# Two-layer graph network on one core: the third stage gates the pair two ahead, with four buffers for gated rows

### What does this kernel compute?

```python
def _L1_gnn_ref(node_h, edge_h, dist, src, dst, W_node, b_node, W_edge, b_edge, W_dist, b_dist, W_comb):
    node_proj = node_h @ W_node + b_node
    m1 = node_proj[src] * (dist @ W_dist + b_dist)
    m2 = edge_h @ W_edge + b_edge
    m = jnp.tanh(jnp.concatenate([m1, m2], axis=1) @ W_comb)
    h = jax.ops.segment_sum(m, dst, num_segments=N_NODES)
    h = h / jnp.linalg.norm(h, axis=1, keepdims=True)
    return h
```

### What was edited?

The product of the gate gets four buffers in place of two. In step v VectorE now gates pair v+2 in place of v+1; pair 1 is gated ahead of the loop as pair 0 was. The gate's wait for a free buffer (`turned`) moves from two pairs back to four pairs back. The lists of TensorE, ScalarE, GpSimd and SyncE keep their order.

```diff
--- before.py
+++ after.py
@@ -1644,6 +1644,8 @@
     acc = k.nodes[:, :, 0:D]
 
     HELD = TURN
+
+    GATED = 4
     SUMS = 4
     MSGS = 4
     THIRDS = MSG_RING // TURN
@@ -1658,7 +1660,7 @@
         node = room.take(TE, [HELD, 2, HID])
         parts = room.take(P, [HELD, 2, D + HID])
         msg = room.take(TE, [MSG_RING, 2 * D])
-        gated = small.take(TE, [2, 2, HID])
+        gated = small.take(TE, [GATED, 2, HID])
         gated_t = small.take(HID, [2, 2, TE])
         z = small.take(TE, [2, 2 * D])
         onehot = small.take(TE, [MSGS, 2, P])
@@ -1760,7 +1762,7 @@
 
                 at_least(pe, turned_out, v - 1)
                 for n in range(2):
-                    last = pe.transpose(ps_t[s % 2][:, n, :], gated[:, s % 2, n, :], k.ident[0:TE, 0:TE])
+                    last = pe.transpose(ps_t[s % 2][:, n, :], gated[:, s % GATED, n, :], k.ident[0:TE, 0:TE])
                 last.then_inc(turned, 1)
 
             def combine(v, s):
@@ -1810,8 +1812,8 @@
                 r = s % HELD
                 dve.wait_ge(node_in[r], 32 * it + 32)
                 dve.wait_ge(parts_in[r], 16 * it + 16)
-                at_least(dve, turned, v - 1)
-                dve.tensor_tensor(gated[:, s % 2, :, :], node[:, r, :, :], parts[0:TE, r, :, D:D + HID],
+                at_least(dve, turned, v + 1 - GATED)
+                dve.tensor_tensor(gated[:, s % GATED, :, :], node[:, r, :, :], parts[0:TE, r, :, D:D + HID],
                                   ALU.mult).then_inc(gated_ready, 1)
 
             def add_part(v, s):
@@ -1838,8 +1840,8 @@
                 before = step_list(dve, regs, k.node_tile_before, it, NT)
                 for s in range(TURN):
                     v = TURN * it + s
-                    if still(v + 1, PAIRS):
-                        gate(v + 1, s + 1, it + (s + 1) // TURN)
+                    if still(v + 2, PAIRS):
+                        gate(v + 2, s + 2, it + (s + 2) // TURN)
                     if still(v, PAIRS):
                         add_part(v, s)
                     place(v, s)
@@ -1848,6 +1850,7 @@
 
             link(dve.memset(acc[:, :, 0:HID], 0.0))
             gate(0, 0, 0)
+            gate(1, 1, 0)
             rolled_turns(dve, body)
             before = step_list(dve, regs[0:SUM_LAG], k.node_tile_before, STEPS // LIST, NT)
             for v in range(STEPS - SUM_LAG, STEPS):
```

### What does the profiler show before the change?

One profiled execution on the slowest core, in us unless ns is written; L12 is line 12 of the kernel. 1 busy time (PEld: TensorE's weight loads), 2 busy tenths in 40 slices (PEclk: granted clock), 3 DMA queues, 4 the chain that ended last, 5 costly groups with the idle time before them and its releaser, 6 DMA issues. The chain is left out here.

```text
span 1653.2 us, 31051 instructions
## 1 busy us (share of the span) xinstructions
PE 1246.2 (75%) x7674; PEld 937.3 (57%) x7675; DVE 931.5 (56%) x2251; ACT 500.2 (30%) x1106; POOL 1027.0 (62%) x1068
## 2 busy tenths in 40 slices
PE   3591299998888865399989998657777777777774
PEld 2490277776667754277777776445444444444443
DVE  8898466665556544344444443844555555555557
ACT  2770033333333220133333333042222222222221
POOL 6277777777777067777777777127555555655620
PEclk9795599999999976699999999968999999999997
DMA  7634388887777243488888887035565555666631
GB/s 199 188 100 113 92 238 246 253 243 220 227 222 230 75 99 95 128 248 234 236 240 239 234 244 221 26 122 163 164 170 163 168 165 164 168 164 165 167 84 63
DMA packets 243637, 288.36 MB, mean 174 GB/s; under 512 B 77978, under 2 KB 216967, under 8 KB 242831
## 3 DMA queue, kind: packets, MB, share of 16 engines
q1 hardware_dynamic: 187017, 177.16, 33.8%
q0 software_dynamic: 43648, 105.59, 26.1%
q10 hardware_dynamic: 12906, 4.81, 1.4%
HBM read 212.99 MB, written 74.79 MB: 174 GB/s over the span
## 5 line engine op out<-in xcount | busy, mean ns | idle before, releaser
L1717 POOL DMA_INDIRECT ring<-node_dram,tile_src x314 | 296.5, 944 | 250.9 <-DVE work L1814 132.1
L1500 PE MATMUL bank<-ring,work 128*128 x1408 | 385.9, 399 | 43.7 <-issue 24.2
L255 POOL DMA_INDIRECT ring<-atable_dram,tile_src x314 | 312.0, 993 | 125.9 <-issue 89.6
L255 POOL DMA_INDIRECT ring<-btable_dram,tile_src x314 | 303.8, 967 | 99.1 <-issue 91.7
L1500 PEld LDWEIGHTS bank<-ring,work 128*128 128x128 f32 x1408 | 244.1, 192 | 108.4 <-issue 85.4
L1436 ACT ACTIVATE work<-bank 128x384 f32<-128x384 f32 x313 | 153.5, 490 | 436.3 <-PE bank L1479 431.9
L1523 DVE TENSOR_TENSOR nodes<-bank,nodes 128x260 f32 (+1 forms) x352 | 149.3, 424 | 230.6 <-PE bank L1500 228.6
L1820 DVE TENSOR_TENSOR work<-bank,ring 128x512 f32<-128x512 f32 x157 | 108.5, 691 | 225.0 <-PE bank L1770 198.1
L1781 PE MATMUL bank<-ring,work 128*128 x704 | 195.1, 404 | 42.4 <-ACT ring L1733 42.4
L1478 PE MATMUL bank<-w_edge_comb,work 128*128 128x256 f32 x626 | 188.8, 382 | 0.0
L1781 PEld LDWEIGHTS bank<-ring,work 128*128 128x128 f32 x704 | 121.8, 190 | 115.5 <-issue 105.1
(11 more groups left out here) (236 smaller groups left out, 1527.6 us busy)
## 6 DMA issues: line engine op xcount, KB each, us to landing
ring<-parts_dram SPq DMA_DIRECT2D x157, 384.0 KB, 3.5
parts_dram<-work SPq DMA_DIRECT2D x156, 384.0 KB
x_nodes<-in_edge_attr_dram SPq DMA_DIRECT2D x40, 256.0 KB
hot<-in_edge_attr_dram SPq DMA_DIRECT2D x38, 256.0 KB
x_nodes<-in_edge_attr_dram SPq DMA_DIRECT2D x40, 128.0 KB
ring<-atable_dram,tile_src POOLq DMA_INDIRECT x314, 3.6
ring<-btable_dram,tile_src POOLq DMA_INDIRECT x314, 3.5
ring<-node_dram,tile_src POOLq DMA_INDIRECT x314
```

What stands on the lines that cost most here:

```text
L255: pool.indirect_dma_start(self.ring[:, t % (2 * RING), :], None, table_dram, bass.IndirectOffsetOnAxis(ap=k.tile_src[:, t:t + 1], axis=0)) ...
L1500: last = pe.matmul(ps[b], onehot[:, s % MSGS, n, :], pair[:, n * cols:(n + 1) * cols], start=n == 0, stop=n == 1)
L1717: pool.indirect_dma_start(node[:, q % HELD, n, :], None, table_dram, bass.IndirectOffsetOnAxis(ap=k.tile_src[:, t:t + 1], axis=0)).then_in ...
```

### How fast was the old version?

| | |
|---|---|
| time, median of 3 runs | 1652.9 us (1649.13 to 1653.45) |
| the profiled execution: its time, its span | 1654.9 us, 1653.2 us |
| third stage's 157 gates, first to last start | 1111.9 to 1608.9 us |
| span of the whole kernel: PE, DVE, ACT, POOL busy | 1246.2, 931.5, 500.2, 1027.0 us |
| third stage: POOL gathers (314) | 296.5 us, 944 ns each |
| third stage: `add_part` (157), `combine` matmuls (628), `scatter` matmuls (704) | 691, 385, 404 ns each |

### What was predicted before the run?

A PE and DVE loop was taken to set the third stage's 3.15 us a pair; falling to between 2.68 and 2.83, with 0.40 expected, 157 x 0.40 = 63 us gained, gives 1590 us, likely 1572 to 1618.

### What happened to the run time?

The edit saved 5.8% of the run time.

The kernel now takes 1555.05 us (median of 4 runs, 1553.67 to 1556.71) against 1652.09 us before: a ratio of 0.9415 with a 95% interval of 0.9398 to 0.9433, or 97 us.

The account below looks back on a forecast made before the run.

Parts of the forecast that it names:

- a loop of TensorE and VectorE bounds the stage, and that the gate's lead opens it: Third stage: a loop between PE and DVE sets the pace, 3.15 us a pair; the change takes the gate out.
- a loop of TensorE and ScalarE remains and sets the new pace: Third stage: a second loop, of PE and ACT, stays: transpose, copy, tanh, scatter, next transpose; 2.83 us.
- The size of that loop, "1.70 us from the transpose to the scatter and 1.13 us of scatter: 2.83 us": Third stage, PE and ACT loop: 1.70 us to the scatter plus 1.13 us of scatter, 2.83 us a pair.
- The 0.47 us a pair of recorded wait as the most that could be gained: Third stage: PE waited for the gate 95 times, 45.0 us; gaining all 0.47 us gives 2.68 us a pair.
- a short gap ahead of the transposes and the register loads at each turn of eight would stay: Third stage: both stay, so the expected gain is 0.40 us a pair, 157 x 0.40 = 63 us.
- A slower kernel, given a chance of 0.03: Whole kernel: slower with chance 0.03, beside 0.93 for faster by over 0.3% and 0.04 for within 0.3%.
- GpSimd at 60% has room: Third stage: POOL, busy 59.78 us in 100 us, has room for the faster pace.

### Why was the prediction right about the loop and wrong about its size?

The main cause of the measured 97 us (63 were forecast): before, VectorE gated the next pair (multiplied its gathered rows) only after two operations of the step before, place (the one-hot matrix) and add (the sum into the nodes' rows). TensorE's transposes waited for that gate, and VectorE's next add_part, which adds the stored part to the result of TensorE's combine, waited for the combine behind the transposes in TensorE's list. The change takes the gate out of this loop, and a typical step, which is one pair, falls from 3.08 to 2.44 us.

*That a loop of TensorE and VectorE bounds the stage, and that the gate's lead opens it: right.* TensorE's wait for the gate, 45.0 us in 300 us in the middle of the stage before, is gone from the same stretch after. Four buffers with the gate left one pair ahead took 1651.18 us, as before the change; two buffers with the gate two pairs ahead took 1554.62 us, as after it. With two buffers and the gate merely moved ahead of place and add, directly behind add_part, the kernel took 1556.56 us.

*That a loop of TensorE and ScalarE remains and sets the new pace: right.* ScalarE went from 0% to 7% of the chain of waits, and VectorE from 11% to 1%. When the transposes were made to wait until the scatter ahead of them had completed, which starts them some 0.26 us later, the kernel took 1595.00 us: 40 us more, or 0.25 us for each of 157 pairs, so the delay comes back nearly in full.

*The size of that loop, "1.70 us from the transpose to the scatter and 1.13 us of scatter: 2.83 us": wrong.* This is the step that failed. The forecast put a pair between this sum and 2.68 us (3.15 us less all of the recorded wait), at 0.40 us less than before; the mean pair fell to 2.56 us. The loop measured 2.44 us in a typical step, for three reasons. First, the step that was read came soon after the end of a turn of eight (the engines' lists run in turns of eight steps, with register loads between them); in a typical one the way from transposes to scatter was 1.52 us (1409.82 to 1411.34 us), which takes off 0.18 us. Second, 1.13 us reaches to the modelled end of the last scatter matmul, but after the change the transposes, whose input is ready, start before it, 0.97 us after the scatter's start: another 0.16 us. Third, with their weights loaded ahead they release the copy after 0.41 in place of 0.47 us: 0.06 us. The runs show this by degrees: the copy started 0.41 us behind the transposes where the load began 0.22 us ahead of them (the changed kernel) or 0.08 us (the gate directly behind add_part), 0.44 us where it began 0.03 us ahead (the wait for the scatter added, in a typical step: 1405.57 to 1406.01 us), and 0.47 us where it began 0.01 us ahead (the kernel before). Together 2.83 - 0.40 = 2.43 us, as measured within the rounding.

The trace also shows how early the weights come: after the change the transposes' weight load starts at 1416.14 us, inside the scatter that runs to 1416.52 us, while before it began at 1409.81 us, right after the gate (1409.35 + 0.41 = 1409.76 us). Whether TensorE really worked on both in the 0.16 us no run here shows, as the scatter's end is modelled.

*The 0.47 us a pair of recorded wait as the most that could be gained: wrong for the same reason.* The stage, from the first start of the transposes to the last, went from 497.0 to 401.9 us, 95.1 us over 156 steps, or 0.61 us a pair. In the trace TensorE's idle time is counted from the modelled end of the work before it (1409.82 - 0.43 = 1409.39 us, where the scatter's 1408.26 + 1.12 us end) and does not hold the overlap that the waiting prevented; the weight load's idle time in the same step, 0.83 us in place of 0.43 us, hinted at more.

*That a short gap ahead of the transposes and the register loads at each turn of eight would stay: half right.* In a typical step the gap is gone, as the transposes start before the scatter's modelled end. The ends of the turns cost more than before: a whole turn took 25.38 us before (its transposes from 1397.38 to 1422.76 us) and 20.53 us after (1401.36 to 1421.89 us), some 0.7 and 1.0 us more than eight typical steps. With these, the mean pair after is 2.56 us.

*A slower kernel, given a chance of 0.03: did not happen.* Nor was the busier TensorE granted less in the stage: its clock was 1.00 in each 50 us from 1150 to 1600 us before, at 77% busy, and from 1150 to 1500 us after, at 87%. Only the stage's first steps had less (0.50 from 1112 to 1120 us in both).

*That GpSimd at 60% has room: right in effect, misread in size.* Its gathers now start 1.25 us apart, 0.94 us busy and 0.30 us in which the profile shows nothing to wait for; two of them are 2.50 us of the 2.56 us of a pair. Busy share said 76% after the change, but the room is some 0.06 us a pair by this estimate; GpSimd's waits for the gate, 6.4 us for 117 pairs from 1200 to 1500 us, come to as much. Nothing waits for the gathers beyond the first steps of the stage (three waits of the gate, 9.2 us in all, the last ending at 1112.65 us), so they do not set the time yet.

### What carries over to other kernels?

When an engine works through a list in order, draw the loop: what it does between taking a result from another engine and giving back what that engine waits for next. Work that the waiting engine does not need next (here place and add, 0.67 us) belongs behind the hand-over, and here that alone brought the gain with no added buffer (1556.56 us). Size the loop that remains from start to start in several typical steps, not in one, and do not take the idle time recorded before a matmul for the most that its removal can give: here 0.47 us of idle time a pair gave 0.61 us, since with their input early the transposes also started 0.16 us before the modelled end of the scatter ahead.

### What did the runs show of the hardware?

The same matmuls kept TensorE busy for less time when they ran closer together: 76.65 us for 31.7 pairs is 2.42 us a pair before, 87.11 us for 39.0 pairs is 2.23 us after. These times count overlapping matmuls once (the 704 scatter matmuls of 404 ns each before make 195.1 us of busy time, not 284), and the 0.16 us by which the transposes overlap the scatter up to its modelled end are most of the difference.

A gather on GpSimd takes more of its queue (1.25 us) than its busy time shows (0.94 us). The trace of the changed kernel has them one after the other:

```profile
1415.08 0.94 POOL L1719 DMA_INDIRECT ring<-node_dram,tile_src  x1 [0.30 <-issue]
...
1416.33 0.94 POOL L1719 DMA_INDIRECT ring<-node_dram,tile_src  x1 [0.30 <-issue]
...
1417.58 0.94 POOL L1719 DMA_INDIRECT ring<-node_dram,tile_src  x1 [0.30 <-issue]
```

In the kernel before, the first gathers of the stage, which wait for nothing, have the same spacing (1104.88, 1106.13, 1107.38 us). At 1.25 us from start to start, 157 pairs of gathers need 157 x 2.50 = 392 us, close to the 402 us that the stage's transposes now take. That the gathers would be the next limit is an estimate from these rows: no run here shortened the loop of TensorE and ScalarE further.
